# Expert stage of a routed feed-forward kernel: 80 blocks of 256 rows become 49 blocks and 45 units of 128 rows, in a fixed alternating order

## Chip, core and metric

One Trainium2 chip, one of its cores. The metric is device time in microseconds (us) of one execution. TensorE multiplies matrices, VectorE (DVE) and ScalarE (ACT) work on tiles, GpSimd (POOL) and SyncE (SP) mostly start transfers here. Each engine has its own instruction stream, and they meet through semaphores only.

## What is computed

`x` is 32 graphs x 256 nodes x 128 features. A graph attention layer comes first, then a mixture of 16 experts of which each node uses two:

```python
x = x + gnn(_layernorm(x), adj, nodemask, ...)
def ffn(x):                                   # on _layernorm(x)
    gate_logits = x @ gate_w + gate_b
    topk_vals, topk_idx = top_k(gate_logits, 2)
    topk_w = softmax(topk_vals)
    h = relu(einsum('bsh,ehf->bsef', x, w1) + b1)        # 128 -> 256, per expert
    expert_out = einsum('bsef,efh->bseh', h, w2) + b2    # 256 -> 128
    moe = sum(topk_w * expert_out[topk_idx])
    y = x + moe
    return (y - mean(y)) / sqrt(var(y) + 1e-5) * gamma + beta
x = x + ffn(_layernorm(x))
```

8192 nodes with two experts each make 16384 items. All of it is in float32.

## The kernel before

It has three stages.

**Routing stage.** A loop over 16 pairs of graphs, software-pipelined over all engines, does the graph layer, the second normalisation, the gate and the choice of experts. For each node and each of its two choices, a row of 131 numbers is built in `xrow`: the normalised node (128), the row of the result it belongs to (`TO`), the weight of the choice (`WEIGHT`), and a 1 for the first choice or a 0 for the second (`FIRST`). ScalarE builds it in `keep` and `weigh` (L439 to L451). GpSimd writes the rows to the DRAM buffer `sorted_x` by indirect DMA, 128 rows each (`scatter`, L371, eight per pair). Each expert has a region of `sorted_x`, and `count` holds how far each is filled. `xrow` and `rows` have two slots, so a slot is filled again when its eight DMAs have landed.

**Expert stage.** The regions are cut into blocks of 256 rows. As 16 experts can each leave one block part empty, 80 blocks are always worked through (10 turns of a loop over 8 buffers, `IN_RING`); what an expert's last block lacks is filled with pad rows first (L280 to L286 on SyncE, L518 to L522 on ScalarE), and blocks beyond the last point to a pad block. VectorE works out a table `tab`, one number per block, with the expert and the first row in it (L856 to L892). Per block:

- SyncE reads the block's number into a register and loads 193 KB of the expert's data (first-layer weights, both biases) to `wb` and 131 KB of rows to `xb` (`load_block`, L289). A buffer is loaded again when the result of the block eight before is made (`yb_done`).
- TensorE transposes both tiles of 128 rows (L1147), VectorE copies them to SBUF (L900), TensorE does layer 1 (L1155), ScalarE the bias and relu (L531), TensorE layer 2 (L1165) from `w2`, which is held for all experts. In TensorE's order stand, per turn, the transposes of block b, layer 1 of b - 1 and layer 2 of b - 2.
- ScalarE makes `x_first`, the node times `FIRST` (L537); VectorE adds the second bias (L908), casts the row numbers (L911), and makes weight times result plus `x_first` (L915), so that the residual comes in once.
- GpSimd writes each tile of 128 result rows (64 KB) to `token_y` by an indirect DMA (L396). Pad rows have numbers beyond the end and are dropped. `yb` has four buffers (`RING`); VectorE waits for the DMAs of the block four before (`yb_out`).

Between its blocks VectorE adds beta to `xmid`, four tiles at a time (`add_beta`, L923).

**Combine stage.** When all result DMAs have landed, both results of a node are loaded, added, normalised, scaled and added to `xmid`, in 16 groups.

A wait is attached to an instruction of an engine, or stands as a semaphore instruction of its own in the engine's queue. Reading a register from a tile (`value_load`) is an instruction of the queue: a TENSOR_LOAD followed by register operations and a range check.

Of the kernel before, what the change touches and what calls it, by code (L numbers as in the profile page):

```python
# [21 lines left out]
F32 = mybir.dt.float32  # L22
# [7 lines left out]
P = 128  # L30
# [17 lines left out]
IN_RING = 8  # L48
RING = 4
NBLK = -(-(TOKENS * TOPK // BT + EXPERTS) // IN_RING) * IN_RING  # L50
BTURNS = NBLK // IN_RING
CAP = TOKENS + BT
PAD_ROW = EXPERTS * CAP

TO, WEIGHT, FIRST = D, D + 1, D + 2
RW = D + 3
B1, B2, W2 = HID, HID + FC, HID + FC + D
WCOLS = W2 + FC * D
# [15 lines left out]

def valid(pair):
    return not isinstance(pair, int) or 0 <= pair < PAIRS


def build(nc, x, adj, nodemask, gnn_w, gnn_b, gnn_a1, gnn_a2, att_b, gate_w, gate_b, experts, gamma, beta, out):
    ctx = ExitStack()  # L80
    with ctx:
# [3 lines left out]
        def sem(name):  # L85
# [3 lines left out]
        sorted_x = nc.dram_tensor("sorted_x", (PAD_ROW + BT, RW), F32, kind="Internal").ap()  # L89
# [8 lines left out]
        pad_rows = sb("pad_rows", [P, TPB, RW])  # L98
        result_row = sb("result_row", [P, TOPK, TILES])
        iota_e = sb("iota_e", [P, EXPERTS])  # L100
        iota_p = sb("iota_p", [P, 1])
        first_row = sb("first_row", [P, EXPERTS])
# [59 lines left out]
        nblk = sb("nblk", [P, EXPERTS])  # L162
        last_blk = sb("last_blk", [P, EXPERTS])
        past = sb("past", [P, 2, EXPERTS])
        blk = sb("blk", [P, 8])
        tab = sb("tab", [1, P], I32)
# [4 lines left out]
        w2 = sb("w2", [P, EXPERTS, FC * D])  # L171
        wb = sb("wb", [P, IN_RING, W2])
        xbT = sb("xbT", [P, RING, BT])
        hid = sb("hid", [P, RING, FC, BT])
        yb = sb("yb", [P, RING, TPB, D])
        x_first = sb("x_first", [P, RING, TPB, D])
        y_row = sb("y_row", [P, RING, TPB], I32)
# [40 lines left out]
        block_in = [sem(f"block_in{q}") for q in range(IN_RING)]  # L218
        xbT_ps_done, xbT_done, l1_done, hid_done, first_done, l2_done, yb_done = (
            sem("xbT_ps_done"), sem("xbT_done"), sem("l1_done"), sem("hid_done"), sem("first_done"), sem("l2_done"), sem("yb_done"))  # L220
        yb_out = [sem(f"yb_out{q}") for q in range(RING)]
# [22 lines left out]

        @block.sync
        def _(sp):
# [15 lines left out]
            def load_w2(e):  # L262
                sp.dma_start(w2[:, bass.ds(e, 1), :], experts[bass.ds(e, 1), :, W2:WCOLS].rearrange("a p c -> p a c")
                             ).then_inc(w2_in, 16)
# [10 lines left out]
            with sp.Fori(1, PAIRS) as i:  # L275
                load_adj(i)
                load_w2(i)


            sp.dma_start(sorted_x[PAD_ROW:PAD_ROW + BT, :].rearrange("(p t) c -> p t c", t=TPB),  # L280
                         pad_rows[:, :, :]).then_inc(filled, 16)
            sp.wait_ge(fill_done, 1)
            for e in range(0, EXPERTS, 2):
                row = sp.value_load(fill_row[0:1, e:e + 1], min_val=0, max_val=PAD_ROW - BT)
                sp.dma_start(sorted_x[bass.ds(row, BT), :].rearrange("(p t) c -> p t c", t=TPB),
                             pad_rows[:, :, :]).then_inc(filled, 16)  # L286
            sp.wait_ge(table_done, 1)

            def load_block(k, q):  # L289
                b = k * IN_RING + q  # L290
                entry = sp.value_load(tab[0:1, bass.ds(b, 1)], min_val=0, max_val=PAD_ROW * EXPERTS + EXPERTS - 1)
                e = (entry & (EXPERTS - 1)).with_bounds(min_val=0, max_val=EXPERTS - 1)
                row = (entry >> (EXPERTS.bit_length() - 1)).with_bounds(min_val=0, max_val=PAD_ROW)
                if begun(k):

                    sp.wait_ge(yb_done, b - IN_RING + 1)
                    sp.sem_inc(sp_passed, 1)
                sp.dma_start(wb[:, q, :], experts[bass.ds(e, 1), :, 0:W2].rearrange("a p c -> p (a c)")
                             ).then_inc(block_in[q], 16)
                if not begun(k) and q == 0:  # L300

                    sp.wait_ge(filled, 16 * (EXPERTS + 1))
                    sp.wait_ge(scattered[0], 16 * SCATTERS * PAIRS // 2)
                    sp.wait_ge(scattered[1], 16 * SCATTERS * PAIRS // 2)
                sp.dma_start(xb[:, q, :, :], sorted_x[bass.ds(row, BT), :].rearrange("(p t) c -> p t c", t=TPB)
                             ).then_inc(block_in[q], 16)

            for q in range(IN_RING):
                load_block(0, q)
            with sp.Fori(1, BTURNS) as k:  # L310
                for q in range(IN_RING):
                    load_block(k, q)


            for q in range(RING):
                sp.wait_ge(yb_out[q], 16 * TPB * NBLK // RING)

# [15 lines left out]
        def _(pool):  # L333
# [3 lines left out]
            g.memset(pad_rows[:, :, :], 0.0).then_inc(pool_step, 1)  # L337
# [6 lines left out]
            for k in range(TOPK):  # L344
                g.memset(xrow[:, :, k, :, FIRST], 1.0 - k).then_inc(const_done, 1)
# [6 lines left out]
            for dst, pattern, base, by_partition in (  # L352
                    (iota_e[:, :], [[1, EXPERTS]], 0, 0), (iota_p[:, :], [[0, 1]], 0, 1),
                    (first_row[:, :], [[CAP, EXPERTS]], 0, 0), (result_row[:, :, :], [[1, TOPK], [2 * P, TILES]], 0, 2),
                    (pad_rows[:, :, TO], [[2, TPB]], 2 * TOKENS, 2 * TPB)):
# [34 lines left out]

            with pool.Fori(0, NBLK // RING) as k:
                for q in range(RING):
# [26 lines left out]
        def _(act):  # L419
# [105 lines left out]
            def relu(k, q):  # L525
                b = k * IN_RING + q
                act.wait_ge(l1_done, b + 1)
                if begun(k) or q >= RING:
                    act.wait_ge(l2_done, b - RING + 1)
# [688 lines left out]
```

## Time and profile before

| | |
|---|---|
| median of 3 runs | 498.92 us (498.38 to 499.53) |
| profiled execution | 499.87 us, its span 498.1 us |
| mean granted TensorE clock | 0.838 |
| busy, share of the span | TensorE 63%, VectorE 66%, ScalarE 54%, GpSimd 69% |
| DMA | 73.61 MB, mean 148 GB/s |

The span goes from the first to the last instruction of the core. Busy shares are means over three stages: routing to about 213 us, expert to about 434 us, combine to the end.

### The profile page before, as it was taken

The numbers are of one execution on the slowest core, as the hardware profiler recorded it, in microseconds if no ns is written. First come the engines' busy times: TensorE is split into PE (matmuls) and PEld (weight loads), VectorE is DVE, ScalarE is ACT, GpSimd is POOL, SyncE is SP. The second block draws the span as 40 slices with busy tenths as digits, with TensorE's granted clock in tenths as the row PEclk, the third lists the DMA queues.
The fourth block names the chain that finished last, engine by engine and source line by source line (L and its number), as shares of the span: only waits on it lengthen the run. The fifth ranks groups of instructions, "written<-read, shape, count | busy, mean of one in ns | idle before, by whom it ended". The sixth has DMA issues, their size and how long they took to land.

```text
span 498.1 us, 11526 instructions
## 1 busy us (share of the span) xinstructions
PE 315.7 (63%) x2155; PEld 273.3 (55%) x2156; DVE 327.6 (66%) x1600; ACT 269.9 (54%) x723; POOL 345.6 (69%) x378
## 2 busy tenths in 40 slices
PE   3886787887789532059888887888878887000000
PEld 2666776776578521049777776777767776000000
DVE  4989879888978844017666656566565655079992
ACT  2677778768775431026555555555545555036552
POOL 5732777777777776706777777777777777637884
PEclk9899799888978655559999999999999999555555
DMA  8931334333433114757666655655656550097943
GB/s 195 268 107 55 103 112 157 107 103 119 146 107 117 56 54 128 159 142 207 195 192 182 176 173 166 182 174 170 181 161 180 174 147 6 0 306 219 258 125 105
DMA packets 72347, 73.61 MB, mean 148 GB/s; under 512 B 10244, under 2 KB 68174, under 8 KB 72325
## 3 DMA queue, kind: packets, MB, share of 16 engines
q1 hardware_dynamic: 51412, 50.04, 35.5%
q0 software_dynamic: 9216, 17.01, 10.2%
q10 hardware_dynamic: 11696, 6.32, 4.7%
q8 instruction: 7, 0.11, 0.1%
q14 instruction: 16, 0.12, 0.1%
HBM read 49.87 MB, written 25.55 MB: 151 GB/s over the span
## 4 chain that ended last, share of the span: by engine, by line
issue 31%; POOL 23%; DVE 18%; PE 11%; DMA 6%; ACT 6%; POOLq 1%; ACTq 1%; DVEq 1%; SPq 1%
POOL token_y L396 15%; POOL sorted_x L374 8%; ACT z L559 3%; DVE rs L973 2%; DMA token_y<-yb,y_row 2%; DMA sorted_x<-xrow,rows 2%; DVE xmid L700 2%; PE psum L1058 2%; PE psum L1155 2%; PE psum L1065 2%; PE psum L1075 1%; PE psum L1165 1%; DVE st L719 1%; DVE i L774 1%; DVE att L648 1%
## 5 line engine op out<-in xcount | busy, mean ns | idle before, releaser
L396 POOL DMA_INDIRECT token_y<-yb,y_row x160 | 158.5, 991 | 62.3 <-issue 46.0
L374 POOL DMA_INDIRECT sorted_x<-xrow,rows x128 | 123.1, 962 | 41.4 <-issue 39.4
L531 ACT ACTIVATE hid<-psum,wb 128x256 f32<-128x256 f32 x160 | 67.2, 471 | 113.8 <-PE psum L1155 113.8
L1155 PE MATMUL psum<-xbT,wb 128*128 128x256 f32 x320 | 89.9, 404 | 27.3 <-DVE xbT L900 27.2
L1165 PEld LDWEIGHTS psum<-w,hid 128*128 128x128 f32 x640 | 84.8, 193 | 5.0 <-issue 0.8
L908 DVE TENSOR_TENSOR yb<-psum,wb 128x256 f32<-128x256 f32 x80 | 34.0, 425 | 80.9 <-DMA token_y<-yb,y_row 75.1
L1165 PE MATMUL psum<-w,hid 128*128 x640 | 85.3, 277 | 0.4 <-DVE yb L915 0.4
L1155 PEld LDWEIGHTS psum<-xbT,wb 128*128 128x128 f32 x320 | 55.4, 193 | 44.7 <-DVE xbT L900 40.1
L537 ACT ACTIVATE x_first<-xb 128x128 f32<-128x128 f32 x160 | 55.0, 397 | 0.0
L915 DVE SCALAR_TENSOR_TENSOR yb<-yb,xb,x_first 128x128 f32<-128x128 f32 x160 | 49.3, 349 | 0.5
L900 DVE COPY xbT<-psum 128x256 f32<-128x256 f32 x80 | 33.5, 418 | 24.1 <-PE psum L1147 24.1
L1147 PE MATMUL psum<-ident_aug,xb 128*128 128x128 f32 x160 | 31.4, 279 | 21.8 <-DMA xb<-sorted_x 21.8
L1075 PE MATMUL psum<-h_sb,att 128*128 128x129 f32 x256 | 37.1, 301 | 2.1 <-DVE att L648 2.1
L559 ACT ACTIVATE z<-y,rs 128x128 f32<-128x128 f32 x64 | 26.4, 482 | 18.9 <-DVE rs L973 18.9
L1075 PEld LDWEIGHTS psum<-h_sb,att 128*128 128x128 f32 x256 | 34.8, 216 | 3.2 <-issue 3.2
L1147 PEld LDWEIGHTS psum<-ident_aug,xb 128*128 128x128 f32 x160 | 20.5, 145 | 22.9 <-issue 21.2
L648 DVE SCALAR_TENSOR_TENSOR att<-psum,mask_t,sig 128x256 f32<-128x256 f32 x64 | 29.8, 470 | 3.2 <-issue 1.4
L1083 PE MATMUL psum<-ident_aug,xn 128*128 128x128 f32 x64 | 12.5, 328 | 30.5 <-ACT xn L482 30.5
L404 POOL TENSOR_TENSOR z<-z,gamma_bc 128x512 f32<-128x512 f32 x16 | 20.2, 1262 | 16.2 <-ACT z L559 15.8
L1058 PEld LDWEIGHTS psum<-w_aug,xnT 128*128 128x128 f32 x128 | 22.3, 230 | 15.8 <-issue 11.7
L482 ACT ACTIVATE xn<-xmid,rs 128x128 f32 (+1 forms) x64 | 26.4, 482 | 8.3 <-DVE rs L760 6.4
L472 ACT ACTIVATE sig<-psum,h_sb 128x256 f32<-128x256 f32 x64 | 25.9, 477 | 5.9 <-DVE att L648 5.8
(135 smaller groups left out, 555.3 us busy)
## 6 DMA issues: line engine op xcount, KB each, us to landing
wb<-experts_dram SPq DMA_DIRECT2D x80, 193.0 KB
xb<-sorted_x SPq DMA_DIRECT2D x80, 131.0 KB
adj_in<-adj_dram SPq DMA_DIRECT2D x32, 256.0 KB
got<-token_y SPq DMA_DIRECT2D x16, 512.0 KB, 4.4
out_dram<-res ACTq DMA_DIRECT2D x16, 256.0 KB, 2.6
xmid<-x_dram SPq DMA_DIRECT2D x6, 512.0 KB, 6.9
token_y<-yb,y_row POOLq DMA_INDIRECT x160
w<-experts_dram SPq DMA_DIRECT2D x16, 128.0 KB
```

The source lines that it names most:

```text
L374: pool.indirect_dma_start(sorted_x, bass.IndirectOffsetOnAxis(ap=rows[:, slot, t, k:k + 1], axis=0), xrow[:, slot, k, t, :], None).then_in ...
L396: pool.indirect_dma_start(token_y, bass.IndirectOffsetOnAxis(ap=y_row[:, q, t:t + 1], axis=0), yb[:, q, t, :], None, bounds_check=TOKENS * ...
L531: last = act.activation(hid[:, q % RING, c, :], psum[:, 2 + q % 2, c * BT:(c + 1) * BT], ACT.Relu, bias=wb[:, q, B1 + c:B1 + c + 1])
L537: last = act.activation(x_first[:, q % RING, t, :], xb[:, q, t, 0:D], ACT.Identity, scale=xb[:, q, t, FIRST:FIRST + 1])
L559: last = act.activation(z[:, q, t, :], y[:, q, t, :], ACT.Identity, bias=rs3[:, q, 2, t:t + 1], scale=rs3[:, q, 1, t:t + 1])
L648: last = v.scalar_tensor_tensor(out=att[:, p, t, :], in0=adjT_ps[:, p, t * NODES:(t + 1) * NODES], scalar=mask_t[:, bass.ds((2 * i + p) * ...
L908: n = step(v.tensor_tensor(yb[:, h, :, :], psum[:, 4 + q % 2, 0:TPB * D].rearrange("p (t c) -> p t c", c=D), wb[:, q, None, B2:B2 + D].bro ...
L915: last = v.scalar_tensor_tensor(out=yb[:, h, t, :], in0=yb[:, h, t, :], scalar=xb[:, q, t, WEIGHT:WEIGHT + 1], in1=x_first[:, h, t, :], op ...
L1075: last = mm(agg_v[:, p, it, :], att[:, p, jt, it * P:(it + 1) * P], h_sb[:, slot, p, jt, 0:D + 1], start=(jt == 0), stop=(jt == TPG - 1))
L1147: last = tr(psum[:, q % 2, t * P:(t + 1) * P], xb[:, q, t, 0:D], ident[:, :])
L1155: last = mm(psum[:, 2 + q % 2, c * BT:(c + 1) * BT], wb[:, q, c * P:(c + 1) * P], xbT[:, q % RING, :], start=True, stop=True)
L1165: last = mm(psum[:, 4 + q % 2, t * D:(t + 1) * D], hid[:, q % RING, c, t * P:(t + 1) * P], w2[:, e, c * D:(c + 1) * D].rearrange("p a c -> ...
```

## The change

The experts' regions are cut differently. `FULL` = 49 blocks of 256 rows can always be filled entirely; what is left of all experts fits in `TAILS` = 45 units of 128 rows. The 94 units are worked through in a fixed order (`ORDER`): four blocks, then a block and a tail in turn. The loops of all five engines are written out, so waits compare with constants. The table has 256 entries, the first row of each unit and its expert apart.

A row of `xrow` and `sorted_x` has 258 numbers: the node, then the residual (the node again for the first choice, zeros for the second; the zeros are written once), the row number as an integer, the weight. `x_first`, `y_row` and the cast go, and `keep` gets one more copy per pair. First-layer weights (128 KB per unit) have buffers of their own: SyncE loads the first 11, and ScalarE loads that of unit u + 11 behind the relu of unit u. Both biases of all experts are loaded in the routing stage. Rows are loaded by SyncE, when the DMAs of the unit 11 before have landed. `yb` has eight buffers. ScalarE and VectorE now read the unit's expert from the table too.

```diff
-IN_RING = 8
+FULL = (ITEMS - EXPERTS * (BT - 1)) // BT + 1
+TAILS = (ITEMS - FULL * BT) // P + EXPERTS - 1
+UNITS = FULL + TAILS
+AHEAD = FULL - TAILS
+ORDER = tuple(range(AHEAD)) + tuple(b for i in range(TAILS) for b in (AHEAD + i, FULL + i))
+IN_RING = 11
 RING = 4
-NBLK = -(-(TOKENS * TOPK // BT + EXPERTS) // IN_RING) * IN_RING
+OUT_RING = 8
-TO, WEIGHT, FIRST = D, D + 1, D + 2
-RW = D + 3
+RES, TO, WEIGHT = D, 2 * D, 2 * D + 1
+RW = 2 * D + 2
+def tiles_of(u):
+    return TPB if ORDER[u] < FULL else 1
+def sent(u, ring):
+    return sum(tiles_of(v) for v in range(u % ring, u + 1, ring))
...
+        def load_w1(engine, u):
+            e = engine.value_load(tab[0:1, P + ORDER[u]:P + ORDER[u] + 1], min_val=0, max_val=EXPERTS - 1)
+            engine.dma_start(w1_sb[:, u % IN_RING, :], w1[bass.ds(e, 1), :, :].rearrange("a p c -> p (a c)")
+                             ).then_inc(w1_in[u % IN_RING], 16)
...
+            def load_unit(u):
+                q, n = u % IN_RING, tiles_of(u)
+                row = sp.value_load(tab[0:1, ORDER[u]:ORDER[u] + 1], min_val=0, max_val=PAD_ROW + P - n * P)
+                if u >= IN_RING:
+                    v = u - IN_RING
+                    sp.wait_ge(yb_out[v % OUT_RING], 16 * sent(v, OUT_RING))
+                    sp.sem_inc(sp_passed, 1)
+                sp.dma_start(xb[:, q, 0:n, :], sorted_x[bass.ds(row, n * P), :].rearrange("(p t) c -> p t c", t=n)
+                             ).then_inc(unit_in[q], 16)
+            for u in range(IN_RING):
+                load_w1(sp, u)
+            sp.wait_ge(filled, 16 * (EXPERTS + 1))
+            sp.wait_ge(scattered[0], 16 * SCATTERS * PAIRS // 2)
+            sp.wait_ge(scattered[1], 16 * SCATTERS * PAIRS // 2)
+            sp.sem_inc(sp_passed, 1)
+            for u in range(UNITS):
+                load_unit(u)
...
+            def send(u):
+                q, h = u % IN_RING, u % OUT_RING
+                pool.wait_ge(yb_done, u + 1)
+                pool.sem_inc(pool_passed, 1)
+                for t in range(tiles_of(u)):
+                    pool.indirect_dma_start(
+                        token_y, bass.IndirectOffsetOnAxis(ap=xb[:, q, t, TO:TO + 1].bitcast(I32), axis=0),
+                        yb[:, h, t, :], None, bounds_check=ITEMS - 1, oob_is_err=False).then_inc(yb_out[h], 16)
...
-                act.copy(xrow[:, slot, :, :, 0:D], xn2[:, None, :, :].broadcast_to([P, TOPK, TPP, D])).then_inc(x_kept, 1)
+                act.copy(xrow[:, slot, 1, :, 0:D], xn2[:, :, :])
+                act.copy(xrow[:, slot, 0, :, 0:2 * D].rearrange("p t (a c) -> p t a c", c=D),
+                         xn2[:, :, None, :].broadcast_to([P, TPP, 2, D])).then_inc(x_kept, 1)
...
+            def relu(u):
+                n = tiles_of(u) * P
+                e = bass.ds(act.value_load(tab[0:1, P + ORDER[u]:P + ORDER[u] + 1], min_val=0, max_val=EXPERTS - 1), 1)
+                act.wait_ge(l1_done, u + 1)
+                if u >= RING:
+                    act.wait_ge(l2_done, u - RING + 1)
                 for c in range(FC):
+                    last = act.activation(hid[:, u % RING, c, 0:n], psum[:, 2 + u % 2, c * BT:c * BT + n], ACT.Relu,
+                                          bias=b1_sb[:, c, e])
                 last.then_inc(hid_done, 1)
-                for t in range(TPB):
-                    last = act.activation(x_first[:, q % RING, t, :], xb[:, q, t, 0:D], ACT.Identity,
-                                          scale=xb[:, q, t, FIRST:FIRST + 1])
+            for u in range(UNITS):
+                relu(u)
+                if u + IN_RING < UNITS:
+                    load_w1(act, u + IN_RING)
...
+            def unit_x(u):
+                n = tiles_of(u) * P
+                dve.wait_ge(xbT_ps_done, u + 1)
+                if u >= RING:
+                    dve.wait_ge(l1_done, u - RING + 1)
+                v.tensor_copy(xbT[:, u % RING, 0:n], psum[:, u % 2, 0:n]).then_inc(xbT_done, 1)
+            def unit_y(u):
+                q, h, n = u % IN_RING, u % OUT_RING, tiles_of(u)
+                e = bass.ds(dve.value_load(tab[0:1, P + ORDER[u]:P + ORDER[u] + 1], min_val=0, max_val=EXPERTS - 1), 1)
+                if u >= OUT_RING:
+                    dve.wait_ge(yb_out[h], 16 * sent(u - OUT_RING, OUT_RING))
+                dve.wait_ge(l2_done, u + 1)
+                s = step(v.tensor_tensor(
+                    yb[:, h, 0:n, :], psum[:, 4 + u % 2, 0:n * D].rearrange("p (t c) -> p t c", c=D),
+                    b2_bc[:, e, :].broadcast_to([P, n, D]), ALU.add))
+                dve.wait_ge(dve_step, s)
+                for t in range(n):
+                    last = v.scalar_tensor_tensor(out=yb[:, h, t, :], in0=yb[:, h, t, :],
+                                                  scalar=xb[:, q, t, WEIGHT:WEIGHT + 1],
+                                                  in1=xb[:, q, t, RES:RES + D], op0=ALU.mult, op1=ALU.add)
                 last.then_inc(yb_done, 1)
+            for u in range(UNITS + 2):
+                if u < UNITS:
+                    unit_x(u)
+                if u >= 2:
+                    unit_y(u - 2)
+                if u % 3 == 2 and u // 3 < GROUPS:
+                    add_beta(u // 3)
...
+            for u in range(UNITS + 2):
+                e0 = expert_of(u) if u < UNITS else None
+                if u < UNITS:
+                    turn_x(u)
+                if 1 <= u <= UNITS:
+                    layer1(u - 1)
+                if u >= 2:
+                    layer2(u - 2, e2)
+                e1, e2 = e0, e1
```

The steps of `turn_x`, `layer1` and `layer2` on TensorE stay, with widths of 256 or 128 and a wait for `w1_in` in `layer1`. In place of 15 small operations VectorE does 34 for the table.

## Rows read from the trace of the kernel before

**Rows 1.** Windows: engines' busy time, TensorE clock, DMA share, GB/s.
```profile
225.00:410.00 185.00, 159.18 (x1034) 139.41 (x1033) 113.92 (x384) 104.22 (x295) 140.46 (x142) 1.00 0.61 178
```
**Rows 2.** Timeline of TensorE, first blocks (start, duration).
```profile
222.64 1.82 PE L1165 MATMUL psum<-w,hid 128*128 x8
224.30 0.38 PE L1147 MATMUL psum<-ident_aug,xb 128*128 128x128 f32 x2
...
225.39 1.05 PE L1165 MATMUL psum<-w,hid 128*128 x8
226.28 0.38 PE L1147 MATMUL psum<-ident_aug,xb 128*128 128x128 f32 x2
```
**Rows 3.** Timeline of GpSimd, both ends of the expert stage.
```profile
211.78 0.96 POOL L374 DMA_INDIRECT sorted_x<-xrow,rows  x1 [0.30 <-issue]
226.55 0.99 POOL L396 DMA_INDIRECT token_y<-yb,y_row  x1 [13.81 <-DVE yb L915]
...
432.57 0.98 POOL L396 DMA_INDIRECT token_y<-yb,y_row  x1 [0.30 <-issue]
```
**Rows 4.** Costliest groups, GpSimd: busy, mean ns, idle before.
```profile
L396 POOL DMA_INDIRECT token_y<-yb,y_row x160 | 158.5, 991 | 62.3 <-issue 46.0 <-DVE yb L915 16.2
L374 POOL DMA_INDIRECT sorted_x<-xrow,rows x128 | 123.1, 962 | 41.4 <-issue 39.4 <-DVE rows L674 1.7 <-ACT xrow L450 0.3
```
**Rows 5.** Waits: total us, times, longest.
```profile
DVE yb L908 <- DMA token_y<-yb,y_row: 75.1, 72, 2.1
```
**Rows 6.** Timeline of VectorE in the expert stage.
```profile
226.48 0.42 DVE L908 TENSOR_TENSOR yb<-psum,wb 128x256 f32<-128x256 f32 x1 [0.49 <-PE psum L1165]
...
227.01 0.62 DVE L915 SCALAR_TENSOR_TENSOR yb<-yb,xb,x_first 128x128 f32<-128x128 f32 x2
227.54 0.42 DVE L900 COPY xbT<-psum 128x256 f32<-128x256 f32 x1
...
237.36 0.68 DVE L923 TENSOR_TENSOR xmid<-xmid,beta_bc 128x512 f32 x1
```
**Rows 7.** Register loads by line: ns min/median/max, first and last start.
```profile
L520 ACTq TENSOR_LOAD <-fill_row x8: 284/374/484, 192.7 to 200.9; - x8
L520 ACTq FUSED_REGOPS  x8: 152/152/173, 193.2 to 201.3; - x8
L520 ACTq SEQ_ASSERT  x8: 18/18/29, 193.4 to 201.4; - x8
...
L284 SPq TENSOR_LOAD <-fill_row x8: 283/358/610, 192.7 to 201.5; - x8
...
L1170 PEldq TENSOR_LOAD <-tab x80: 297/302/508, 220.0 to 419.4; - x80
```
**Rows 8.** Timeline of ScalarE, end of the routing stage.
```profile
192.42 1.04 ACT L444 COPY xrow<-xn 128x1024 f32<-128x1024 f32 x1
...
193.64 8.31 ACTq L521 DMA_DIRECT2D sorted_x<-pad_rows  x8
```
**Rows 9.** Timeline of SyncE, start of the expert stage.
```profile
193.68 9.18 SPq L285 DMA_DIRECT2D sorted_x<-pad_rows  x8
...
214.34 0.35 SPq L305 DMA_DIRECT2D xb<-sorted_x  x1
...
216.09 0.33 SPq L305 DMA_DIRECT2D xb<-sorted_x  x1
```
**Rows 10.** Timeline of VectorE, first and last operation of the table.
```profile
192.59 0.17 DVE L857 SCALAR_TENSOR_TENSOR past<-count,first_row 128x16 f32<-128x16 f32 x1
...
195.11 0.16 DVE L889 SCALAR_TENSOR_TENSOR blk<-blk 128x1 f32<-128x1 f32 x1
```
**Rows 11.** Timeline, one pair of the routing stage.
```profile
114.73 0.29 ACT L450 ACTIVATE xrow<-lead 128x4 f32<-128x4 f32 x2
...
116.28 0.27 DVE L674 TENSOR_REDUCE rows<-picked 128x8 int32<-128x128 f32 x1
...
120.61 0.96 POOL L374 DMA_INDIRECT sorted_x<-xrow,rows  x1 [0.30 <-issue]
```

More of the change, by code:

```diff
@@ new lines, in _ @@
+            for u in range(IN_RING):
[6 more added lines that the diff above has]
+                load_unit(u)
+            for u in range(UNITS - OUT_RING, UNITS):
+                sp.wait_ge(yb_out[u % OUT_RING], 16 * sent(u, OUT_RING))
+            sp.sem_inc(sp_passed, 1)
@@ L856, in _ @@
             v.tensor_copy(fill_row[:, :], count[:, :]).then_inc(fill_done, 1)
[L857 to L858 removed]
+            n = step(v.tensor_tensor(held[:, :], count[:, :], first_row[:, :], ALU.subtract))
             dve.wait_ge(dve_step, n)
[L860 removed]
+            n = step(v.tensor_copy(cnt_i[:, 0, :], held[:, :]))
             dve.wait_ge(dve_step, n)
@@ L885, in _ @@
+            step(v.tensor_tensor(start_row[:, 1, :], first_row[:, :], taken[:, :], ALU.add))
+            n = step(v.tensor_tensor(held[:, :], held[:, :], taken[:, :], ALU.subtract))
             dve.wait_ge(dve_step, n)
-            n = step(v.scalar_tensor_tensor(out=blk[:, 6:7], in0=blk[:, 0:1], scalar=float(CAP), in1=blk[:, 5:6],
+            n = step(v.tensor_scalar(cnt_i[:, 0, :], held[:, :], float(P - 1), None, ALU.add))
+            dve.wait_ge(dve_step, n)
+            n = step(v.tensor_scalar(cnt_i[:, 1, :], cnt_i[:, 0, :], P.bit_length() - 1, None, ALU.arith_shift_right))
@@ L887, in _ @@
+            dve.wait_ge(dve_step, n)
+            n = step(v.tensor_tensor(blk[:, :, 5], blk[:, :, 3], blk[:, :, 4], ALU.mult))
+            dve.wait_ge(dve_step, n)
+            n = step(v.scalar_tensor_tensor(out=blk[:, 0, 3:4], in0=blk[:, 0, 5:6], scalar=float(BT), in1=blk[:, 0, 2:3],
+                                            op0=ALU.mult, op1=ALU.add))
+            n = step(v.scalar_tensor_tensor(out=blk[:, 1, 3:4], in0=blk[:, 1, 5:6], scalar=float(P), in1=blk[:, 1, 2:3],
                                             op0=ALU.mult, op1=ALU.add))
@@ L888, in _ @@
             dve.wait_ge(dve_step, n)
-            v.scalar_tensor_tensor(out=blk[:, 7:8], in0=blk[:, 6:7], scalar=float(EXPERTS), in1=blk[:, 3:4],
+            n = step(v.tensor_scalar(blk[:, :, 1], blk[:, :, 4], -float(PAD_ROW), float(PAD_ROW), ALU.mult, ALU.add))
+            dve.wait_ge(dve_step, n)
+            step(v.tensor_tensor(entry[:, :, 0], blk[:, :, 3], blk[:, :, 1], ALU.add))
+            n = step(v.tensor_scalar(blk[:, 0, 0:1], iota_p[:, :], float(FULL), None, ALU.is_ge))
+            dve.wait_ge(dve_step, n)
@@ L1150, in layer1, with turn_x @@
-            def layer1(b, q, early):
-                pe.wait_ge(xbT_done, b + 1)
-                if not early:
-                    pe.wait_ge(hid_done, b - 1)
+            def turn_x(u):
+                q = u % IN_RING
+                pe.wait_ge(unit_in[q], 16 * (u // IN_RING + 1))
+                if u >= 2:
+                    pe.wait_ge(xbT_done, u - 1)
+                for t in range(tiles_of(u)):
+                    last = tr(psum[:, u % 2, t * P:(t + 1) * P], xb[:, q, t, 0:D], ident[:, :])
+                last.then_inc(xbT_ps_done, 1)
@@ L1181, in _ @@
[L1181 to L1190 removed]
+            e1 = e2 = None
```

284 lines of the change are left out of this document (105 added, 179 removed).

## The prediction

> **What bounds the kernel now.** I read the stage table first, then GpSimd's groups, the waits, and the timelines at both ends of the expert stage. All times in us, in the profiled execution: 499.87 with a span of 498.1, so 1.77 lie outside it. It ran 0.95 above the median of the runs, 498.92. Differences are worked out on the span and taken off the median.
>
> The expert stage is the stretch from 225 to 410 in [rows 1] and some more. TensorE is busy 159.2 of 185 there, and that misleads: a matmul's record overlaps the next. The timeline of TensorE where nothing holds it back shows the next block's transposes 1.98 after the last one's [rows 2]; blocks in the steady stage come every 2.59. What comes every 2.59 is a pair of GpSimd's indirect DMAs, each a write of 128 result rows to `token_y`. The first starts at 226.55, the 160th at 432.57 [rows 3]: 206.02 over 159 steps, **1.2957 per DMA**. Its row explains the step: 0.99 busy and an idle 0.3 before nearly every one that ends on "issue", that is on nothing [rows 4]. Idle for data is 16.2 in nine waits, and 13.8 of it is the first [rows 3, 4]. VectorE in turn waits 75.1 for those DMAs to land [rows 5]: the others are held back by GpSimd. So the stage lasts as long as GpSimd has result tiles to send, full or half empty: a tile of pad rows costs a step like any other. The routing stage is paced the same way, 128 DMAs of 0.96 plus 0.3, with 3 of idle beyond that [rows 4]; the last starts at 211.78 [rows 3].
>
> **What the change takes away.** 80 blocks of two tiles are 160 DMAs. 49 blocks and 45 units are 98 + 45 = 143. 17 fewer at 1.2957: **-22.0**. At the undisturbed step, 0.983 + 0.30 [rows 4], the 142 steps left last 182.2 instead of 184.0: a lower bound 1.8 further down. The 16 loop turns on GpSimd cost nothing I can price beyond that, since 0.30 stands before a DMA inside a turn too.
>
> **What it adds, engine by engine.** Two units (a block and a tail, three tiles) have 3 x 1.2957 = 3.89 to hide in.
>
> TensorE: a block 1.98, of it 0.89 layer 2 [rows 2]. A tail has half of each step: about 1.0. Pair 2.98, or 77% of its time; now 1.98 of 2.59, 76%. The granted clock was 1.00 from 225 to 410 [rows 1] at that load, so I keep the upper of its two levels. The reading of the expert's number was there before.
>
> VectorE: from a block's first addition (L908) to its next copy (L900) 1.06, of which the second scaled addition is 0.27 [rows 6]; the small cast behind the addition goes, but what follows waits for the addition anyway. A tail has one scaled addition and half the first: about 0.67. Before it comes the new register load of `unit_y`, priced next at 0.63 with its register operations, which can run while the copy (0.42) does. So 1.06 + 0.65 and 0.67 + 0.65, plus two thirds of the beta addition, 0.68 [rows 6]: 3.5 per pair. Without that overlap 4.0, which is 0.1 over 3.89, +5 over 45 pairs. I take the overlap: ScalarE's first register load, at 192.7 [rows 7], ran under its copy from 192.42 to 193.46 [rows 8].
>
> ScalarE: it loses the two first-row products and keeps two activations, 0.84 in a block. What grows is its queue: two register loads and a DMA issue per unit. The fill of the pad rows is the same sequence, a load and an issue: 8 in 8.31 [rows 8], (8.31 - 0.36) / 7 = 1.14 each. Its load alone is 0.374 + 0.152 + 0.018 [rows 7] and three gaps of 0.03: 0.63. I add 0.15 for the two bias addresses and 0.1 for wait and dispatch (estimates: two register operations of the 0.04 kind and their gaps). Sum **2.0 per unit**. Those loads ran while SyncE made the same ones; TensorE's in the expert stage have a median of 0.302 [rows 7], and with 0.29 twice the sum is 1.84. Middle 1.92; GpSimd needs a unit every 1.5 x 1.2957 = 1.94. A near tie, the narrowest place of this change. Only 83 of the 94 units carry a load; after the last one, 16 tiles (11 units) are left, 20.7 of GpSimd. At 2.0 the stage lasts 83 x 2.0 + 20.7 = 186.7 against 184.0: +2.7; at 1.84 nothing. I take **+0.8**. If the cover is gone, each further 0.1 costs 8.3, and what is late next is layer 2 on TensorE, then `yb`, then GpSimd.
>
> SyncE: one register load and one issue per unit, 1.14 as on ScalarE, against 1.94; each waits until the unit eleven before is sent, which leaves ten units, some 19, of cover. Bytes: 226 KB per DMA now (193 + 131 per block, 64 per tile), then (258 + 129 + 2 x 128 + 3 x 64) / 3 = 278. The share of the DMA engines goes from 0.61 [rows 1] to 0.75 at most: covered, from nothing to a few tenths in landing, which the eight buffers of `yb` hide.
>
> **The start of the stage.** SyncE now puts eleven weight loads ahead of the rows. Its pad fills begin at 193.68 and take 9.18 for eight [rows 9], so it is free at 202.9. The table comes earlier: 15 operations ran from 192.59 to 195.27 [rows 10], 0.18 each; 19 more make it +3.5, about 200. Eleven weight loads at ScalarE's 1.14 end at 215.4. The rows were asked for at 214.34 [rows 9], when the last DMA of the routing stage had landed, with the register already loaded; now a load and its operations (0.7 to 0.8) follow: first rows 216.2, second 217.4. Layer 1 of the first block stands behind the transposes of the second on TensorE, so the second counts: 216.09 [rows 9] before, **+1.3**. Bounds 0 (the weights no longer compete with these rows) and +2.7 (SyncE's own step in the fills, (9.18 - 0.35) / 7 = 1.26 [rows 9]).
>
> **The routing stage.** A row of 258 instead of 131 numbers doubles the bytes; GpSimd's duration did not follow bytes between 524 per row (0.962) and 512 (0.991) [rows 4], so nothing is taken. ScalarE gets one more copy of 512 per partition a pair of graphs, about 0.55 (half of 1.04 for 1024 [rows 8]). Cover: weights of a pair are ready at 115.02 and row numbers at 116.55, its first DMA starts at 120.61 [rows 11], so 3.75 of slack. Bounds 0 and +1 (the first pairs have less). The zeroing of the second half, 1024 numbers, falls on GpSimd's head, before its first input. Bias, the second-layer bias and the smaller pads are loaded under the routing stage: 0.
>
> **Sum.** -22.0 + 1.3 + 0.8 = **-19.9**: 480.0 for the profiled execution, **479.0** for the median. The combine stage after the last DMA keeps its 65.5 (498.1 - 432.57).
>
> **Rivals.** Differences within 0.2% (1.0 us) are about what a measurement of this kernel can't tell from no change.
>
> *ScalarE sets the pace, but not enough to lose.* With 2.03 to 2.2 per unit the stage lasts 189 to 203, and the time is 483 to 498. For it: the tie above, and that a load took up to 0.484 on ScalarE [rows 7]. Against: it was the first; with little else loading, 0.284. VectorE without overlap falls here too.
>
> *ScalarE's queue makes it slower.* The point is (432.57 - 227.85 - 20.7) / 83 = 2.22 per unit. If register loads collide with those of four other queues and take the 0.610 that SyncE once saw [rows 7], 1.92 (loads of 0.33) grows by two times 0.28 to 2.48: 83 x 2.48 + 20.7 = 226.5, and 227.85 + 226.5 - 432.57 = +21.8, **521**. Against: TensorE's median of 0.302 over 80 loads in the running stage. The Trainium skill, "DMA: Bandwidth & Descriptors", section "Latency and other measured facts", gives a floor of about 600 ns for such a load; by that the same sum, an estimate, gives 519. This trace disagrees with it: the medians are 0.30 to 0.37 [rows 7].
>
> *Descriptors cost by the byte.* If GpSimd's DMA in the routing stage grows with the row, the gain is gone from 19.9 / 128 = 0.16 per DMA; at twice the 0.96 the time is 479 + 123 = 602. Only the two sizes of [rows 4] speak, against it.
>
> *TensorE's clock falls.* The first block's layer 2 took 1.82, the second's 1.05 [rows 2]. At the lower level, 1.2 GHz, a pair is twice 2.98: 45 x 5.96 + 4 x 3.96 = 284, +100, some 579. The engine's share of work is as before, so nothing speaks for it.
>
> *No change.* The tail units each bring a fixed cost that eats the 17 tiles; this needs 2.2 per unit to a few hundredths.
>
> **Chances.** The forecast (475 to 483) 0.62; ScalarE or VectorE at the limit with part of the gain left (483 to 498) 0.17; no change 0.04; slower by ScalarE's queue 0.10 (0.04 of it at loads of 0.6), by the bytes 0.05, by the clock 0.02. Faster 0.79, same 0.04, slower 0.17. The likeliest one's own range is 475 (no start delay, the undisturbed step) to 483. For 8 in 10, I leave out the slower cases and the last part of the second: 475 to 493.
>
> **What would show it.** Right: 143 DMAs of `token_y` at a step of 1.28 to 1.30, the last starting near 412; idle before them on "issue"; the first near 227.9; the routing stage's last DMA still near 212; 65 after the last. ScalarE's queue: relu after relu 1.8 to 2.0 apart when it lags. Wrong: GpSimd idle on VectorE's `yb` all through the stage with relus 2.2 apart (ScalarE), additions waiting for register loads (VectorE), longer DMAs of `sorted_x` (bytes), matmuls of double length (clock).

## The result, and the profile of the changed kernel

The changed kernel takes **481.3 us** (median of 8 runs, 480.4 to 484.2), the kernel before 498.87 beside it: a ratio of 0.965 (0.963 to 0.967), 17.6 us less. Forecast were 479.0, in a range of 475 to 493. The profiled execution has 481.25 us and a span of 479.0, so 19.1 of span went. They went here: 20.95 out of the stretch between first and last result DMA, 1.03 out of what follows, and 2.88 were given back ahead of it.

GpSimd's groups on the page (busy us, mean ns | idle before it), which answer to [rows 4]:

```profile
L421 POOL DMA_INDIRECT token_y<-yb,xb x143 | 142.7, 998 | 60.2 <-issue 31.7
L399 POOL DMA_INDIRECT sorted_x<-xrow,rows x128 | 123.6, 965 | 41.7 <-issue 38.7
```

The 143 are there, each of 0.998 instead of 0.991. The scatter's rows are twice as long and its DMAs take 0.965 instead of 0.962: GpSimd pays by the DMA, not by the byte. Both ends of the expert stage in its timeline, for [rows 3]:

```profile
211.55 0.96 POOL L399 DMA_INDIRECT sorted_x<-xrow,rows  x1 [0.30 <-issue]
229.43 0.99 POOL L421 DMA_INDIRECT token_y<-yb,xb  x1 [16.92 <-DVE yb L976]
...
414.50 0.98 POOL L421 DMA_INDIRECT token_y<-yb,xb  x1 [0.31 <-issue]
```

From 229.43 to 414.50 are 142 steps of 1.3034 (time from one start to the next), where there were 159 of 1.2957. The start is 2.88 later although the scatter ended 0.23 earlier, and 64.5 are left after the last start, where 65.5 were. The waits (total us, times, longest), for [rows 5]:

```profile
DVE yb L971 <- PE psum L1216: 57.6, 70, 2.7
...
ACT hid L561 <- PE psum L1205: 56.6, 26, 30.0
ACT hid L561 <- PE psum L1216: 50.7, 39, 1.8
...
ACT hid L561 <- issue: 31.8, 29, 1.7
...
POOL token_y L421 <- DVE yb L976: 28.5, 39, 16.9
```

GpSimd's own row takes reading: 39 waits on VectorE of 28.5 look like starvation, but 16.9 are the first one. The 38 others have 11.6, 0.305 each, the same 0.30 that stands before a DMA which waits for nothing. GpSimd is still never kept waiting. VectorE has stopped waiting for landings, since `yb` has eight buffers now; it waits for TensorE's second layer instead, and that layer in turn waits 26 times for ScalarE's relu (9.5 in all). ScalarE's rows take reading too: two of them name TensorE, with 30.0 for the first block alone. But the timeline below has the same idle time before a relu, some 1.25 before a block and 1.04 before a tail, whether TensorE or "issue" is named. So in the middle of the stage ScalarE waits for its own queue. The windows row for [rows 1] shows the rest in order, with the clock at 0.99 and the DMA engines at 0.69:

```profile
225.00:410.00 185.00, 162.57 (x1080) 141.76 (x1078) 113.33 (x344) 69.73 (x187) 138.48 (x139) 0.99 0.69 199
```

ScalarE's timeline in the middle of the stage:

```profile
308.42 0.62 ACT L561 ACTIVATE hid<-psum,b_sb 128x128 f32<-128x128 f32 x2 [1.07 <-issue]
309.21 0.34 ACTq L271 DMA_DIRECT2D w_sb<-w_dram  x1
310.29 0.84 ACT L561 ACTIVATE hid<-psum,b_sb 128x256 f32<-128x256 f32 x2 [1.25 <-PE psum L1216]
311.08 0.34 ACTq L271 DMA_DIRECT2D w_sb<-w_dram  x1
312.15 0.62 ACT L561 ACTIVATE hid<-psum,b_sb 128x128 f32<-128x128 f32 x2 [1.03 <-PE psum L1205]
313.29 0.37 ACTq L271 DMA_DIRECT2D w_sb<-w_dram  x1
```

A weight load follows its relu by 0.79, and the next relu follows that load by 1.08: 1.87 per unit, nothing between. The last pair is 1.14 apart: 0.35 is lost in the queue there. Such a gap comes every nine units or so, some 17.5 us, so that units 4 to 82 come 1.94 apart here (1.95 in two further executions). GpSimd's unit is 1.5 x 1.3034 = 1.955. **The near tie of the prediction is a tie to one per cent.**

Register loads (ns min/median/max, first and last start), for [rows 7]:

```profile
L556 ACTq TENSOR_LOAD <-tab x94: 277/288/519, 203.4 to 400.7; - x94
...
L320 SPq TENSOR_LOAD <-tab x94: 262/274/510, 216.6 to 395.1; - x94
...
L270 SPq TENSOR_LOAD <-tab x11: 267/376/467, 203.3 to 215.4; - x11
...
L967 DVEq TENSOR_LOAD <-tab x94: 303/317/547, 224.3 to 403.4; - x94
```

Five queues load registers at once and the medians in the stage stay at 0.27 to 0.32. The only slow ones are SyncE's eleven ahead of the stage. Its timeline there, for [rows 9]:

```profile
193.90 9.39 SPq L315 DMA_DIRECT2D sorted_x<-pad_rows  x8
204.17 12.24 SPq L271 DMA_DIRECT2D w_sb<-w_dram  x11
217.33 4.69 SPq L326 DMA_DIRECT2D xb<-sorted_x  x5
```

Eleven weight loads end at 216.41 (215.4 was forecast), the first rows are asked for at 217.33 (216.2).

### The profile page after: what moved, and what is told of

Read it like the earlier page. It is cut to its first block, busy times and chain, and to the rows that moved or that the text cites. A ratio compares the mean times of both kernels' runs of the same rounds, so it can differ in the third digit from the quotient of the medians.

```text
span 479.0 us, 11821 instructions
## 1 busy us (share of the span) xinstructions
PE 301.2 (63%) x2128; PEld 260.8 (54%) x2128; DVE 320.5 (67%) x1550; ACT 233.3 (49%) x607; POOL 331.1 (69%) x362
## 4 chain that ended last, share of the span: by engine, by line
PE 21%; DVE 20%; issue 15%; ACTq 10%; DMA 10%; ACT 9%; POOL 8%; SPq 5%; DVEq 1%; POOLq 0%
PE psum L1216 8%; PE psum L1205 6%; POOL sorted_x L399 5%; DMA token_y<-yb,xb 3%; ACT hid L561 3%; ACTq L556 3%; ACT z L584 3%; ACTq L270 3%; DMA xb<-sorted_x 3%; ACTq L271 2%; DVE rs L1019 2%; POOL token_y L421 2%; DVE st L661 2%; DMA sorted_x<-xrow,rows 2%; DVE xmid L725 1%
## 5 line engine op out<-in xcount | busy, mean ns | idle before, releaser
L421 POOL DMA_INDIRECT token_y<-yb,xb x143 | 142.7, 998 | 60.2 <-issue 31.7
L561 ACT ACTIVATE hid<-psum,b_sb 128x256 f32<-128x256 f32 (+1 forms) x188 | 69.3, 419 | 139.2 <-PE psum L1205 56.6
L1216 PE MATMUL psum<-w_sb,hid 128*128 x572 | 83.7, 284 | 10.1 <-ACT hid L561 9.5
L1216 PEld LDWEIGHTS psum<-w_sb,hid 128*128 128x128 f32 x572 | 75.3, 193 | 19.5 <-issue 16.7
L1205 PE MATMUL psum<-xbT,w_sb 128*128 128x256 f32 (+1 forms) x376 | 82.1, 342 | 2.3 <-DVE xbT L962 2.0
L971 DVE TENSOR_TENSOR yb<-psum,b_bc 128x256 f32<-128x256 f32 x94 | 33.9, 360 | 63.4 <-PE psum L1216 57.6
L1205 PEld LDWEIGHTS psum<-xbT,w_sb 128*128 128x128 f32 x376 | 58.0, 193 | 7.6 <-DVE xbT L962 4.5
L976 DVE SCALAR_TENSOR_TENSOR yb<-yb,xb 128x128 f32<-128x128 f32 x143 | 46.0, 350 | 3.3
L1195 PEld LDWEIGHTS psum<-ident_aug,xb 128*128 128x128 f32 x143 | 16.9, 144 | 31.4 <-DMA xb<-sorted_x 24.2
L1129 PEld LDWEIGHTS psum<-ident_aug,xn 128*128 128x128 f32 x64 | 8.7, 173 | 36.8 <-ACT xn L512 36.8
```

The costliest lines, as they stand in the source:

```text
L421: pool.indirect_dma_start(token_y, bass.IndirectOffsetOnAxis(ap=xb[:, q, t, TO:TO + 1].bitcast(I32), axis=0), yb[:, h, t, :], None, bounds ...
L561: last = act.activation(hid[:, u % RING, c, 0:n], psum[:, 2 + u % 2, c * BT:c * BT + n], ACT.Relu, bias=b1_sb[:, c, e])
L971: s = step(v.tensor_tensor(yb[:, h, 0:n, :], psum[:, 4 + u % 2, 0:n * D].rearrange("p (t c) -> p t c", c=D), b2_bc[:, e, :].broadcast_to([ ...
L976: last = v.scalar_tensor_tensor(out=yb[:, h, t, :], in0=yb[:, h, t, :], scalar=xb[:, q, t, WEIGHT:WEIGHT + 1], in1=xb[:, q, t, RES:RES + D ...
L1195: last = tr(psum[:, u % 2, t * P:(t + 1) * P], xb[:, q, t, 0:D], ident[:, :])
L1205: last = mm(psum[:, 2 + u % 2, c * BT:c * BT + n], w1_sb[:, u % IN_RING, c * P:(c + 1) * P], xbT[:, u % RING, 0:n], start=True, stop=True)
```

## The experiments

They ask two things. Is it the number of result DMAs that sets the stage, with ScalarE's queue as second limit just behind it? And what made the start 2.9 later? The page's chain of work doesn't settle the first: after the change it runs through ScalarE's queue (10% of the span) and hardly through the result DMAs (2%, where they had 15%), as it follows whichever came last. "First", "last" and "step" are those of result DMAs in the run's own trace; a transfer has landed when its last packet has been moved. The runs came in four lots, one chip each, beside the kernel before (498.8, 500.0, 499.7 and 498.6), so the ratios are what is compared between lots.

**The changed kernel again.**

> The changed kernel once more, as the measure for the three kernels that run beside it on the same chip. All theories: 481.3, ratio 0.965, the last result DMA at 414 to 415.

Measured: 481.2, ratio 0.966 (0.964 to 0.969); first 229.16, step 1.3007, last 413.86. Three executions of this kernel have steps of 1.3034, 1.3007 and (in the last pair below) 1.3075, which is 1.0 us over the stage.

**17 result DMAs put back**, of pad rows only, spread over the stage:

```diff
+                if extra(u):
+                    pool.indirect_dma_start(
+                        token_y, bass.IndirectOffsetOnAxis(ap=pad_rows[:, TO:TO + 1].bitcast(I32), axis=0),
+                        yb[:, h, 0, :], None, bounds_check=ITEMS - 1, oob_is_err=False).then_inc(yb_out[h], 16)
```

> 17 result DMAs put back: behind 17 of the units GpSimd sends one more tile whose row numbers all lie beyond the end, so nothing is written. Everything else stays. Theory 'the number of GpSimd's DMAs sets the stage': 17 x 1.30 = 22 more, 503; as ScalarE and the others only get slack, nothing of it is hidden. Rival 'the gain came from less work and deeper buffers on the other engines': no change, 481.

Measured: 505.87, ratio 1.013 (1.010 to 1.015). 160 DMAs at a step of 1.3040, first 230.49, last 437.83:

```profile
437.83 0.98 POOL L426 DMA_INDIRECT token_y<-yb,xb  x1 [0.31 <-issue]
```

The last start is 23 to 24 later than in the changed kernel's two executions (414.50 and 413.86), for 17 DMAs that write nothing. Between first and last result DMA it is 22.3 to 22.6; the rest lies ahead of the stage, where the routing stage ended 1.0 later in this execution. The whole gain is their number, and without it this kernel is slower than the one before: by 3.9 at the start (0.8 of it the routing stage's end, 212.61 for 211.78) and 159 x 0.008 = 1.3 in the step.

**One more register load per unit on ScalarE.**

```diff
+                act.value_load(tab[0:1, P + ORDER[u]:P + ORDER[u] + 1], min_val=0, max_val=EXPERTS - 1)
```

> ScalarE reads the unit's register once more per unit, to no use. Its queue grows by a register load with its operations, 0.6 per unit: 1.88 to 2.48. Theory 'ScalarE's queue lies just below GpSimd and takes over when it grows': 83 units at 2.48 and 16 tiles at 1.30 are 227 against 185, that is 42 more, 523, with relus 2.48 apart and GpSimd idle in every pair. Rival 'register loads run aside of the units': 481 to 485.

Measured: 520.2, ratio 1.039 (1.037 to 1.043); relu after relu 2.459, last 454.20. ScalarE's timeline:

```profile
302.29 0.63 ACT L562 ACTIVATE hid<-psum,b_sb 128x128 f32<-128x128 f32 x2 [1.59 <-PE psum L1217]
303.09 0.34 ACTq L271 DMA_DIRECT2D w_sb<-w_dram  x1
304.70 0.84 ACT L562 ACTIVATE hid<-psum,b_sb 128x256 f32<-128x256 f32 x2 [1.78 <-PE psum L1217]
```

2.459 - 1.949 = 0.51 for one read of a register, with the two instructions behind it (1.949 is the pace of the run with 94 DMAs below, on the same chip). For 83 units that is 42; between first and last result DMA 37.6 of it are seen (222.66 for 185.07). The forecast's second rival needed 2.22 per unit to decide: half of this read was the distance.

**Blocks first, tails after them.**

```diff
-ORDER = tuple(range(AHEAD)) + tuple(b for i in range(TAILS) for b in (AHEAD + i, FULL + i))
+ORDER = tuple(range(UNITS))
```

> The same 94 units, but all 49 blocks first and then the 45 tails. Theory 'GpSimd sets the pace, with ScalarE's queue just below it at 1.88 per unit': during the blocks GpSimd is the slower (2.60 against 1.88), during the tails ScalarE is (1.88 against 1.30). Of the tails 34 carry a load, 34 x 1.88 + 11 x 1.25 = 78 against 45 x 1.30 = 58.5 for GpSimd; a lead of at most eight units (about 10) is made up before: 8 to 15 slower, 489 to 496, with GpSimd idle before its last DMAs. Rival 'only the number of DMAs counts': 481.

Measured: 494.9, ratio 0.990 (0.988 to 0.992). GpSimd's timeline among the tails:

```profile
399.79 0.98 POOL L421 DMA_INDIRECT token_y<-yb,xb  x1 [0.88 <-DVE yb L976]
401.67 0.98 POOL L421 DMA_INDIRECT token_y<-yb,xb  x1 [0.89 <-DVE yb L976]
403.53 0.98 POOL L421 DMA_INDIRECT token_y<-yb,xb  x1 [0.88 <-DVE yb L976]
```

A tail gives GpSimd one DMA but costs ScalarE what a block does, so DMAs come at ScalarE's 1.87 there, and the time that ScalarE had to spare among the blocks (2.6 against 1.87) is lost. By the ratios the alternation is worth some 12 us (0.990 less 0.965): ScalarE's cost goes by the unit and GpSimd's by the tile, and only their mix makes the tie.

**The tails' weights loaded by SyncE.**

```diff
+                if u >= IN_RING and tiles_of(u) == 1:
+                    load_w1(sp, u)
...
-                if u + IN_RING < UNITS:
+                if u + IN_RING < UNITS and tiles_of(u + IN_RING) == TPB:
```

> The weights of the tail units are loaded by SyncE behind their rows; ScalarE keeps those of the blocks. ScalarE's queue then has 1.87 for a block and about 0.8 for a tail, 2.7 per pair instead of 3.75. Theory 'GpSimd's DMAs set the pace of the stage, ScalarE only almost': no change, 481 within 1.5, steps of result DMAs 1.29 to 1.30. Rival 'ScalarE's queue sets it': the step falls with it until VectorE's 3.4 to 3.5 per pair, 1.17 per DMA, that is 142 x 0.13 = 18 less, 463.

Measured: 483.3, ratio 0.969 (0.968 to 0.971): no gain, and a little over the 481 within 1.5 that was expected. ScalarE's wait from 240 to 400 us:

```profile
ACT hid L563 <- PE psum L1207: 95.0, 79, 2.5
```

It now waits for layer 1 at nearly every unit, so its queue is no longer behind, and yet nothing is faster: GpSimd stays at its step, even 1.3127 with DMAs of 1.008 instead of 0.998, and none of its waits in that stretch is over 0.3. GpSimd alone is enough to hold the stage.

**94 result DMAs instead of 143**, first with the expert stage otherwise as it is. The kernel leaves out the second tile of every block, and its combine stage adds other data, so the last result DMA is what is compared, not the time:

```diff
-                for t in range(tiles_of(u)):
+                for t in range(1):
```

> The second tile of each block is not sent, so GpSimd has 94 DMAs (122 in all) and the result lacks 49 tiles; the combine stage reads the same amount of other data. Shows the next limit. Theory 'ScalarE's queue is next, at 1.88': the relus are 1.88 apart, the last DMA starts at about 224 + 83 x 1.88 + 11 x 1.25 + 3 = 397 instead of 414.5, 464. Rival 'TensorE or VectorE is next' (2.98 and 3.5 per pair): nothing of it shows before ScalarE's 3.76, so it would need a slower TensorE or VectorE than in the rows. Rival 'everything but GpSimd has ample slack': 122 + 230 as the last start, 352 plus what follows, about 420.

Measured: 480.37, ratio 0.961 (0.958 to 0.963). The expectation was 397 for the last start, and it came at 408.61, which is a miss: ScalarE's step with its gaps is 1.95, not the 1.88 that was put in, which is half of it. 93 steps from 231.41 are 1.905 each. Relus come 1.949 apart here as in the changed kernel, though GpSimd waits 63.5 for results between 240 and 400 us: the 1.95 is the pace of ScalarE's own queue. Taking a third of its DMAs from the engine that sets the pace moved the end of the stage by 6 us (8 counted from the first result DMA). ScalarE stands right behind it.

**94 result DMAs, and the tails' weights by SyncE**: both edits in one.

> The second tile of every block is not sent, and the combine stage adds rows of the adjacency instead of results, so the stage is to be compared by the start of its last result DMA, not by the time; and the tails' weights are loaded by SyncE. Theory (GpSimd's 143 DMAs and ScalarE's queue are two limits of the same size, 1.95 us for a unit): with both relieved the stage runs at the next limit, VectorE or SyncE, at 1.72 to 1.82 us for a unit, and the last of 94 result DMAs starts at 392 to 401, where the one relief alone left 408.6 and the other 416. Rival (the stage is bound by what every unit shares, landing of rows or the chain through TensorE and VectorE, and GpSimd and ScalarE only follow it): last start at 407 or later.

Measured: 461.4 us, ratio 0.924 (0.922 to 0.926). The last two starts in GpSimd's timeline, and SyncE's in the middle of the stage:

```profile
388.19 0.98 POOL L423 DMA_INDIRECT token_y<-yb,xb  x1 [0.92 <-DVE yb L978]
389.48 0.98 POOL L423 DMA_INDIRECT token_y<-yb,xb  x1 [0.30 <-issue]
```

```profile
302.82 0.33 SPq L271 DMA_DIRECT2D w_sb<-w_dram  x1
303.97 1.50 SPq L326 DMA_DIRECT2D xb<-sorted_x  x2
306.22 0.33 SPq L271 DMA_DIRECT2D w_sb<-w_dram  x1
307.37 1.48 SPq L326 DMA_DIRECT2D xb<-sorted_x  x2
```

The last of 94 starts at 389.48: 1.727 per unit, 2.5 us under the bottom of what was expected (392 to 401). Each relief alone gave 6 us or none; together they give 25. That is what a tie of two limits does. What holds the stage then was not settled: SyncE issues three loads per pair, back to back, in 3.40 (1.70 per unit), and waits for 1.8 in all between 240 and 385 us, which fits best, but TensorE is 96% busy there too.

**The start: the first eleven weights by ScalarE**, as ScalarE has nothing to do from 203 to 224.

```diff
-            for u in range(IN_RING):
-                load_w1(sp, u)
...
+            for u in range(IN_RING):
+                load_w1(act, u)
```

> The first eleven weight loads move from SyncE's queue to ScalarE's, which stands idle from 203 to 224. Theory 'the start was late because of SyncE's queue': the first rows are asked for at about 215.1 instead of 217.33, right after the routing stage's last DMA has landed, the first result DMA starts at 227.2 instead of 229.4, and the time falls by 2.2 to about 479. Rival 'the start was late because rows of twice the size take longer to land': the rows are asked for earlier, but the time falls by 1.4 at most, to 480 or more.

Measured: 482.0, ratio 0.967 (0.965 to 0.969): no gain. SyncE was free early, and then waited for the scatter to land (203 to 222 us; the changed kernel's first execution has no such row, since SyncE came there too late to wait, and the kernel before had 10.0):

```profile
SPq L331 <- DMA sorted_x<-xrow,rows: 12.8, 1, 12.8
```

Its rows were asked for at 217.88. The scatter's last DMA started at 211.58, as in the changed kernel, but landed at 216.4 instead of 214.0. Moving the weights didn't do that. In the changed kernel as it is, beside this run on the same chip, the scatter's last DMA started at 211.60 and landed at 216.6, with the weights asked for over the same stretch (204.5 to 216.5, here 204.7 to 216.4). There SyncE waited for the scatter as well, behind its eleven weight loads:

```profile
SPq L333 <- DMA sorted_x<-xrow,rows: 0.6, 1, 0.6
```

Its rows were asked for at 217.94. On this chip the landing ended with the queue, so a free queue had nothing to gain. From the scatter's last start to its landing it takes 2.5, 5.0 and 2.4 in three executions of the changed kernel, 4.4 to 5.1 in this lot's altered kernels, 2.1 to 3.8 in those of the other lots and 1.9 in the kernel before; what makes it long is open. My theory, that SyncE's queue alone made the start late, fell: behind the queue stands the landing, sometimes at the same time.

Both moves together (tails by SyncE, first weights by ScalarE):

> Both moves together. Theory 'GpSimd sets the pace, SyncE's queue made the start late': about 479, as with the first alone. Rival 'ScalarE sets the pace': 461.

Measured: 483.2, ratio 0.968 (0.966 to 0.970); first 230.06, step 1.3139. Neither 479 nor 461 came: the scatter landed 4.4 after its last start, and the step is that of the tails' move alone.

**The start: the first weights split**, six by SyncE, five by ScalarE when the scatter has landed.

```diff
-            for u in range(IN_RING):
+            for u in range(SP_HEAD):                                   # SP_HEAD = 6
                 load_w1(sp, u)
...
+            act.wait_ge(scattered[0], 16 * SCATTERS * PAIRS // 2)
+            act.wait_ge(scattered[1], 16 * SCATTERS * PAIRS // 2)
+            for u in range(SP_HEAD, IN_RING):
+                load_w1(act, u)
```

> Leaves nothing out: SyncE loads the first layer's weights of units 0 to 5 ahead of its wait for the scatter, ScalarE those of units 6 to 10 after the same wait. Theory (the late start of the changed kernel is SyncE's eleven weight loads, done at 216.4 us, 2.4 us after the scatter had landed; with all eleven moved to ScalarE the transfers collided with the scatter's instead): six loads of 1.19 us from 204.2 end at 211.3, fewer transfers stand beside the scatter, rows are asked for at 214.6 to 215.4 instead of 217.3, the first result DMA starts at 226.7 to 227.5 instead of 229.2, the stage's pace stays, and the time is 479.0 to 479.8. Rival (the start is bound by the landing of the scatter and of the first rows, whoever issues the weights): rows asked for at 216.5 or later, first result DMA at 228.7 or later, time 480.8 to 482.

Measured: **479.1**, ratio 0.960 (0.958 to 0.962). SyncE's timeline, then GpSimd's:

```profile
194.51 9.63 SPq L316 DMA_DIRECT2D sorted_x<-pad_rows  x8
205.12 5.97 SPq L272 DMA_DIRECT2D w_sb<-w_dram  x6
215.63 5.78 SPq L327 DMA_DIRECT2D xb<-sorted_x  x6
```

```profile
212.18 0.96 POOL L400 DMA_INDIRECT sorted_x<-xrow,rows  x1 [0.30 <-issue]
227.47 0.99 POOL L422 DMA_INDIRECT token_y<-yb,xb  x1 [14.32 <-DVE yb L981]
```

From the scatter's last start to the first result DMA it takes 15.29 now, 17.88 in the changed kernel, 14.77 before [rows 3]. The run with 94 DMAs and the tails' weights by SyncE, on the same chip and with the changed kernel's start, takes 17.75. The collision that the theory speaks of isn't borne out, as said above; what the split frees is SyncE's queue. Rows were asked for 0.2 later than expected, as the scatter ended 0.6 later in this execution.

Layer 1 of the first block started 0.85 earlier than in the changed kernel (221.09 against 221.94), the first result DMA 1.96. The rest goes with TensorE's clock. Windows (the third number from the end is the granted clock) of the changed kernel and of this one:

```profile
223.00:224.00 1.00, 1.00 (x4) 0.71 (x4) 0.00 (x0) 0.02 (x1) 0.00 (x0) 0.50 0.77 234
226.00:227.00 1.00, 1.00 (x7) 1.00 (x7) 0.00 (x0) 0.84 (x2) 0.00 (x0) 0.61 0.78 225
```

```profile
223.00:224.00 1.00, 1.00 (x6) 0.89 (x5) 0.42 (x1) 0.84 (x2) 0.00 (x0) 0.68 0.97 279
225.00:226.00 1.00, 1.00 (x9) 0.95 (x8) 0.46 (x2) 0.81 (x2) 0.00 (x0) 1.00 0.88 226
```

TensorE had waited for rows for 18 to 20 us. It began at the lower level (1.2 GHz) and left it at some 226.8 in the one and 223.6 in the other, as the means of 0.61 and 0.68 over a microsecond say. Counted from the start of layer 1 that is 4.8 and 2.5 us. But two further executions of the changed kernel have 3.1 and 3.9, the kernel before 5.5, and the split's second run 3.0. So this part of the 1.96 can't be put down to the split, and what sets the rise was not tried.

Then this split and the changed kernel on one chip:

> Leaves nothing out: the same split of the first weight loads (SyncE units 0 to 5, ScalarE units 6 to 10 after the scatter), now on one chip with the changed kernel itself. If the split gains what its first run against the kernel before showed, it is 1.6 to 2.6 us below the changed kernel, its first result DMA 14.9 to 15.6 us after the routing stage's last DMA started. If that first run was an accident of the chip or of where the routing stage ended, the two are within 0.8 us.

> The changed kernel as it is, beside the split on one chip: 481 to 482 us; first result DMA 17.4 to 18.2 us after the routing stage's last DMA started.

Measured: 480.44, ratio 0.963 (0.960 to 0.966), and 481.98, ratio 0.966 (0.963 to 0.969). The split is 1.5 below, a little short of what was expected, and the intervals overlap. From the scatter's last start to the first result DMA: 15.22, as expected, and 18.54, over the expected 18.2. The queue shows in the request for the first rows: 1.4 and 1.3 after the scatter's landing in the two runs of the split, 3.3 and 4.4 in the changed kernel's first execution and its one here. So the start is mended by 2.6 to 3.3 in the traces where the landing is early; 1.5 of it is seen in the times on one chip, and not clear of noise.

## Why the prediction came out

**What sets the stage: right.** It lasts as long as GpSimd has tiles to send, and 17 fewer at 1.2957 gave the -22.0: the same 17, put back, cost 22.3 to 22.6 in the stage. The routing stage's term of nothing held: double rows, last scatter DMA at 211.55.

**The step: a small miss.** It was to stay at 1.2957 or fall, and rose to 1.3034, 142 x 0.0077 = +1.1, because each DMA took 0.007 longer. More traffic stands beside it (199 GB/s for 178 [rows 1]), but three executions of the changed kernel differ by nearly as much among themselves, so the cause stays open.

**ScalarE's term of +0.8: right about the mechanism, not about the price.** 1.95 per unit was measured, inside 1.84 to 2.0. It cost nothing in the changed kernel (`yb` is ready before GpSimd takes it), and the experiments with 94 DMAs show that it is the next limit, 6 to 8 us behind. Its being equal to GpSimd is chance, and the blocks-first order shows how much hangs on the order. The 0.35 gaps were not foreseen.

**The start, +1.3: mis-sized, +2.9 measured**, above even its upper bound of +2.7. Two parts of the term failed. The queue was put too short, and rows were asked for 1.0 to 1.1 later than forecast: SyncE's pad fills ended 0.4 later than before, and the step of its weight loads, taken from ScalarE's fills (1.14), was 1.19, as SyncE's reads there were slow (0.376). And the landing of the rows was left as it was: from the request to the first transposes it took 2.6 and 3.0 us for the first two blocks, where it had been 2.1 and 2.2. The weights beside them are not the reason. With the first weights on ScalarE the last of these had been moved by 218 us, ahead of the rows, and it took 2.6 and 3.1 all the same. What is left is that a block's rows are 258 KB instead of 131; that was not tried by itself. From layer 1 to the first result DMA it took 0.3 less than before. That adds up: 1.3 + 1.0 + 0.8 - 0.3 = 2.8. The forecast treated the start as one queue; the queue, the scatter's landing and the rows' landing stand one behind the other.

**The combine stage: 65.5 were to stay, 64.5 were left.** Not foreseen and not tried.

Added up on the span: -22.0 + 1.1 + 2.9 - 1.0 = -19.0, and 19.1 was measured; -19.9 was forecast. That the median is 2.3 above the forecast is for 0.8 the sum. The rest is how the two profiled executions stand to their medians: before, 0.95 above; after, 0.05 below; and 0.5 is the share of the executions outside their spans.

**The rivals.** Slow register loads didn't come. The Trainium skill, "DMA: Bandwidth & Descriptors", section "Latency and other measured facts", puts the floor of such a load at some 600 ns. This case disagrees: medians of 274 to 317 ns with five queues at it, and a whole further read cost 510 ns. Cost by the byte, refuted by 0.965 against 0.962. The clock stayed at 0.99 in the stage. At the start it rose 4.8 after layer 1 had begun, and 5.5 after it in the kernel before, so it is no part of what the change cost. VectorE without overlap didn't come either: it waits for TensorE.

## What to carry to other kernels

Where one engine's time goes by the piece, count the pieces: 17 DMAs fewer were worth 22 us and their bytes nothing. When a change trades the limiting engine's work for another's, price the other queue per unit, register reads (0.5) and DMA issues included, and mix units so that both limits are met on average; a limit that ties can only be seen by relieving both. At a stage's start look at the queue and at the landing of transfers together, since whichever ends last counts. And compare a run's trace with that of the unaltered kernel on the same chip: the scatter's landing alone differs by 2.5 us between executions of one kernel.

## What the runs showed of the hardware

- **ScalarE's written-out queue loses some 0.35 us every 127 recorded instructions.** That is every nine units of 14 in the changed kernel, and every seven or eight units of 17 with a further register read, so it goes by the instruction and not by the unit. Instruction packets of 8192 bytes pass at like distances (296.7, 313.9 us). The Trainium skill, "Runtime: NRT & Kernel Launch", section "Instruction fetch mechanics", says that the next block of instructions is fetched while the current one runs, and calls the cost "mostly hidden". If these gaps are refills, here they show; that they are was not tested.
- **The same scatter lands at different times.** From its last start to the landing it took 2.5, 5.0 and 2.4 us in three executions of one kernel. Compared with the 2.5 alone, a moved weight load would have looked like the cause.
- **TensorE's clock at a stage's start.** Behind a wait of 18 to 20 us TensorE began at the lower level. The rise came 4.8, 3.1 and 3.9 us after layer 1 had begun in three executions of the changed kernel, and 2.5 and 3.0 in two of the split.
